# A four-layer transformer kernel whose iteration is written as one list of small steps for each engine, with three FFN layers moved one iteration later

## The chip, the cores and the metric

The kernel runs on one core of a Trainium2 chip. The metric is the device time of one execution in microseconds; lower is better. Times quoted as "before" are the median of three runs, and all rows come from one profiled execution.

## The reference

32 sequences of 256 tokens with 128 features go through four post-norm layers; each is `x = layernorm(x + f(x))`, where f is, in order:

```
attention   softmax attention, 16 heads, rank 64, scores = (x Q)(x K)^T / sqrt(128), out = sum over heads of attn x VO
moe         router softmax over 64 experts, top 8, capacity 64 rows of an expert over all tokens in order,
            routed SwiGLU experts (width 96) + one shared SwiGLU expert
linear      16-head linear attention with elu + 1 feature maps, then Wout and bias
ffn         h = silu(x w1 s1) * (x w2 s2); h = gelu(h h1 sh1); h = gelu(h h2 sh2); out = h w3 s3   (width 512)
```

The capacity is counted over all 8192 tokens in order, so after the first sequences no routed expert has a free row, and only the shared expert counts.

## The kernel before

One sequence is one "batch" index, worked on as a [128 features x 256 tokens] or two [128 tokens x 128 features] tiles. All weights stay in SBUF, split in a high and a low part (`...h`, `...l`, type fp32r); `three` (L531 to L533) makes a product out of three such matmuls. Every step waits for a semaphore of the step that feeds it, and every engine works through its own instructions in the order of the program. PE is TensorE, ACT ScalarE, DVE VectorE, POOL GpSimd, SP the queue that loads and stores.

An iteration of the software pipeline holds three sequences: `a` in attention, `b` in the middle layers (`mid`: layernorm, router, shared expert, routed experts, linear attention), `c` in the FFN. `interleave` walks 18 positions; at each one it emits a part of attention and then what `mid` and `ffn` have for this position, with the same position numbers on all engines. `pipeline` unrolls the first and the last iterations and loops over the rest with `Fori`.

Attention goes over eight pairs of heads. For pair p, `y` (PE, bank Y, six matmuls) makes queries and keys; `y_high` (ACT, L903) and `y_low` (DVE, L1136) split them; `guard` (PE, L567, banks Y and G, in 64-row halves of the array) makes approximate scores, whose `row_max` (DVE, L1142) becomes `negm`; `scores` (PE, L583, banks S) makes the scores, to which `minus_max` (PE, L592) adds the negated maximum; `exponentials` (ACT, L917) writes `Ex`; `weigh` (PE, L623, banks O) multiplies by `V`; `combine` (DVE, L1149 and L1154) divides and adds to `acc`. Guard runs one pair ahead of scores. `v_piece` and `v_copy` make V in the banks S and O before.

In `mid`, `x1` (layernorm 1) is turned and multiplied by the router (`logits`, L738); DVE takes the top 8 and, at the end of a chain of small operations, writes `coef` and `flag` (L1289, L1291). At position 6 PE waits for `coef` before the shared expert's down product (`shared_down`, L759), as both use bank M. Position 7 or 8 is `experts`: each engine reads `flag` and runs the loop over the 64 routed experts, or skips it. Then follow layernorm 2, the linear attention and layernorm 3, whose mean and variance are written at position 17.

In `ffn`, layer one (w1, w2; L820, L821) takes four blocks at positions 1 to 4, each followed by Tanh on ACT and two products on DVE; layer two (h1) and layer three (h2) are two halves of 16 matmuls each (L845, L848; bank F), each followed by Gelu on ACT (L1058), a high part on ACT and a low part on POOL (L445); then the last layer (w3, L857 and L860), a turn (L865), the residual (DVE, L1347), layernorm 4 and the store. ACT has one table of functions with Exp and Tanh and another with Gelu; each switch is an ACT_TABLE_LOAD.

## Time and profile before

| what | value |
|---|---|
| median of three runs | 2300.62 us (2300.42 to 2301.06) |
| the profiled execution's own time | 2299.58 us |
| its span, first to last instruction | 2297.8 us |
| its mean granted TensorE clock | 0.981 of full speed |
| PE / DVE / ACT / POOL busy over the span | 92% / 68% / 60% / 31% |
| PE idle that is put down to a wait, 604.09 to 2158.84 us | 87.2 us in 26 iterations |

The span leaves out 1.8 us of launch and end. Busy time of PE is modelled for each matmul as longer than the distance to the next one, so 92% is the share of time in which some matmul is in the array, and short stalls can hide in it.

### The profile page before, as it was taken

What the parts mean: (1) busy time and instruction counts of PE and PEld (TensorE: products, weight loads), DVE (VectorE), ACT (ScalarE), POOL (GpSimd) and SP (SyncE); (2) the same over time, 40 slices, a digit from 0 to 9 for tenths busy, and PEclk for the clock granted to TensorE, in tenths of its full rate; (3) what the DMA queues carried; (4) which work ended last, traced back from release to release, by engine and by line L of the source; (5) the groups of instructions that cost most, each with busy time, mean ns of one, the idle gap of its engine ahead of it and who ended that gap; (6) DMA issues with size and microseconds to landing.
All of it is one profiled execution on the core that took longest, in us unless ns stands there. A gap on an engine that the chain in (4) does not pass through costs nothing.

```text
span 2297.8 us, 58148 instructions
## 1 busy us (share of the span) xinstructions
PE 2116.6 (92%) x18891; PEld 1955.4 (85%) x18891; DVE 1573.3 (68%) x5213; ACT 1375.0 (60%) x2926; POOL 708.6 (31%) x989
## 2 busy tenths in 40 slices
PE   7898999989999999999999999999999999999875
PEld 6798988989888888888888888888888888888874
DVE  6576767667767776667777777766766777777651
ACT  4465656565666666666666666666666666666643
POOL 3142524333232232222223233222232232323223
PEclk9899999999999999999999999999999999999976
DMA  3130404123000000000000000000000000000000
GB/s 106 58 113 28 138 11 119 52 71 98 7 7 7 7 5 7 7 7 7 7 7 7 7 7 7 7 2 7 7 7 7 7 7 7 7 7 7 4 4 5
DMA packets 54149, 56.54 MB, mean 25 GB/s; under 512 B 5872, under 2 KB 51664, under 8 KB 54096
## 3 DMA queue, kind: packets, MB, share of 16 engines
q1 hardware_dynamic: 44880, 43.26, 6.4%
q10 hardware_dynamic: 9216, 12.59, 1.9%
q8 instruction: 31, 0.51, 0.1%
q14 instruction: 22, 0.18, 0.0%
HBM read 51.63 MB, written 4.19 MB: 24 GB/s over the span
## 4 chain that ended last, share of the span: by engine, by line
PE 73%; DVE 9%; issue 8%; ACT 7%; POOL 1%; DVEq 1%; DMA 0%; POOLq 0%; ACTq 0%; SPq 0%
PE O L623 15%; PE S L583 6%; PE S L592 5%; PE Y L567 4%; PE F L845 4%; PE M L702 4%; PE F L848 4%; PE Y L531 3%; PE S L531 3%; PE Y L533 2%; PE Y L532 2%; PE S L532 2%; PE S L533 2%; DVE yl L1136 2%; DVE negm L1142 2%
## 5 line engine op out<-in xcount | busy, mean ns | idle before, releaser
L623 PE MATMUL O<-V,Ex 128*128 128x129 f32 x4096 | 502.3, 276 | 0.1
L623 PEld LDWEIGHTS O<-V,Ex 128*128 128x128 f32 x4096 | 480.5, 192 | 0.3 <-issue 0.3
L917 ACT ACTIVATE Ex<-S 128x512 f32<-128x512 f32 x512 | 277.5, 594 | 159.9 <-PE S L592 156.1
L1154 DVE SCALAR_TENSOR_TENSOR acc<-O,rden,acc 128x128 f32<-128x128 f32 x960 | 292.7, 347 | 17.1
L1136 DVE TENSOR_TENSOR yl<-Y,yh 128x512 fp32r<-128x512 f32 x256 | 175.8, 687 | 171.3 <-ACT yh L903 170.9
L903 ACT ACTIVATE yh<-Y 128x512 fp32r<-128x512 f32 x256 | 152.2, 595 | 212.7 <-PE Y L533 200.3
L445 POOL TENSOR_TENSOR a2l<-FF,a2h 128x512 fp32r<-128x512 f32 x128 | 161.9, 1275 | 244.8 <-ACT a2h L1081 240.2
L1142 DVE TENSOR_REDUCE negm<-Y 128x2 bf16<-128x512 f32 x256 | 175.8, 687 | 86.3 <-PE G L567 80.3
L1058 ACT ACTIVATE FF<-F,sh 128x256 f32<-128x256 f32 x248 | 104.0, 471 | 187.4 <-PE F L848 187.1
L567 PE MATMUL Y<-yh 64*128 64x256 f32 x512 | 127.8, 329 | 79.1 <-DVE yl L1136 78.7
L567 PEld LDWEIGHTS Y<-yh 64*128 64x128 f32 x512 | 75.4, 184 | 126.0 <-issue 92.0
L1149 DVE RECIPROCAL rden<-O 128x2 f32<-128x2 f32 x512 | 82.5, 161 | 145.7 <-PE O L623 140.5
L445 POOL TENSOR_TENSOR a1l<-wgu_in,a1h 128x384 fp32r<-128x384 f32 x128 | 129.2, 1011 | 149.9 <-ACT a1h L953 149.9
L1142 DVE TENSOR_REDUCE negm<-G 128x2 bf16<-128x512 f32 x256 | 174.0, 680 | 0.0
L531 PE MATMUL Y<-xh,QKh 128*128 128x256 f32 x512 | 153.9, 301 | 20.0 <-issue 10.0
L445 POOL TENSOR_TENSOR a1l<-FF,a1h 128x256 fp32r<-128x256 f32 x128 | 93.9, 734 | 249.2 <-ACT a1h L1053 249.2
L592 PE MATMUL S<-ident_bf,negm 128*128 128x128 bf16 x2048 | 158.9, 220 | 0.0
L583 PE MATMUL S<-yh 64*128 64x256 f32 x1024 | 148.7, 285 | 0.0
L533 PE MATMUL Y<-xh,QKl 128*128 128x256 f32 x512 | 145.2, 284 | 0.0
L583 PE MATMUL S<-yh,yl 64*128 64x256 f32 x1024 | 145.2, 278 | 0.0
L532 PE MATMUL Y<-xl,QKh 128*128 128x256 f32 x512 | 145.0, 283 | 0.0
L583 PE MATMUL S<-yl,yh 64*128 64x256 f32 x1024 | 144.8, 277 | 0.0
(268 smaller groups left out, 6063.2 us busy)
## 6 DMA issues: line engine op xcount, KB each, us to landing
wgu_in<-in_wgu SPq DMA_DIRECT2D x128, 192.0 KB, 2.3
wd_in<-in_wd ACTq DMA_DIRECT2D x64, 192.0 KB, 2.6
xT_in<-in_xT SPq DMA_DIRECT2D x32, 128.0 KB, 2.0
x_res<-in_x SPq DMA_DIRECT2D x32, 128.0 KB, 2.1
out<-yout SPq DMA_DIRECT2D x32, 128.0 KB, 1.8
stage_in<-in_h SPq DMA_DIRECT2D x8, 256.0 KB, 3.2
FF<-in_qk SPq DMA_DIRECT2D x4, 256.0 KB, 4.8
stage_in<-in_vo SPq DMA_DIRECT2D x4, 256.0 KB, 6.2
```

What stands on the lines that cost most here:

```text
L445: nc.gpsimd.tensor_tensor(out, full, hi.bitcast(F32), ALU.subtract).then_inc(done.sem, 1)
L531: mm(out, wh, mh, start=True, stop=False)
L532: mm(out, wh, ml, start=False, stop=False)
L533: return mm(out, wl, mh, start=False, stop=True)
L567: ins = mm((Y, G)[j][:, tc * T:(tc + 1) * T], queries(yh, p, j, t), keys(yh, p, j, every), start=(tc == 0), stop=(tc == TC - 1), skip_grou ...
L583: mm(S[j][:, uc * T:(uc + 1) * T], keys(k_half, p, j, u), queries(q_half, p, j, every), start=(uc == 0 and k_half is yh and q_half is yh), ...
L592: ins = mm(S[j][:, c:c + P], negm[:, p % 2, j, tc:tc + 1].to_broadcast([P, P]), ident_bf[:], start=False, stop=(uc == TC - 1 and tc == TC ...
L623: ins = mm(O[j][:, tc * T:tc * T + D + 1], Ex[:, p % 2, j, c:c + P], V[:, uc, h, :], start=(uc == 0), stop=(uc == TC - 1))
L917: act_do(Ex[:, p % 2, j, :], S[j][:], ACT.Exp, scale=SCALE).then_inc(ex_sb.sem, 1)
L1136: v.tensor_tensor(yl[:, p % 2, :], Y[:], yh[:, p % 2, :].bitcast(F32), ALU.subtract)\
L1142: v.tensor_reduce(negm[:, p % 2, j, :], (Y, G)[j][:].rearrange("p (c u) -> p c u", c=TC), AX.X, ALU.max, negate=True).then_inc(negm_sb.sem, 1)
L1154: ins = v.scalar_tensor_tensor(out=acc[:, tc, :], in0=o[:, tc, 0:D], scalar=rden[:, h % 2, tc:tc + 1], in1=(x_res if h == 0 else acc)[:, t ...
```

## The change

`interleave`, its 18 positions and the helper that chained DVE operations are gone. On each engine one function `iteration(a, b, c, d, more)` lists some 20 to 120 small steps in a fixed order of its own; `at(x, step, ...)` emits a step if that sequence exists. An iteration now holds four sequences: the FFN's layer one stays with `c`; its layers two to four (`hidden1`, `hidden2`, `last_layer`, `ffn_turned`, the residual, layernorm 4 and the store) belong to `d = c - 1` and stand in the front half of the list, among attention's first pairs. `hidden1` and `hidden2` are cut in steps of four matmuls (`n` is the half, `kb` the block of the inner dimension). The last two pairs' `weigh` and the combining with layernorm 1 of a sequence move to the head of the next iteration (`b`). `weigh` is emitted for each head; the two heads of a pair share one reciprocal (`denominators`), for which the two banks O become one tile. `shared_down` waits for the reads of the counts (`cum_read`) and not for `coef`. PE waits for the routed experts one pair later than before. SP's order of loads and stores stays, with the store for `d`. POOL's list is: layernorm 1, `a2_low` 0, `x1_low`, the masked weights, `a2_low` 1, `a3_low` 0 and 1, `routed`, layernorm 4 with the centring and scaling of `d`, `x3_low`, layernorm 2, `x2_low`, `x2_bias`, `key_map`, `query_map`, `a1_low` 0 to 3, layernorm 3. No matmul and no activation is added or taken away. The lists of PE, ACT and DVE (set-up steps of the first iteration left out, indentation cut):

```
-def pipeline(engine, attention, mid, ffn, n):
-    interleave(attention, mid, ffn, 1, 0, None, True)
-    interleave(attention, mid, ffn, 2, 1, 0, True)
-    with engine.Fori(3, n - 1) as i:
-        interleave(attention, mid, ffn, i, i - 1, i - 2, True)
-    interleave(attention, mid, ffn, n - 1, n - 2, n - 3, False)
-    interleave(attention, mid, ffn, None, n - 1, n - 2, False)
-    interleave(attention, mid, ffn, None, None, n - 1, False)
+def pipeline(engine, iteration, n):
+    iteration(1, 0, None, None, True)
+    iteration(2, 1, 0, None, True)
+    iteration(3, 2, 1, 0, True)
+    with engine.Fori(4, n - 1) as i:
+        iteration(i, i - 1, i - 2, i - 3, True)
+    iteration(n - 1, n - 2, n - 3, n - 4, False)
+    iteration(None, n - 1, n - 2, n - 3, False)
+    iteration(None, None, n - 1, n - 2, False)
+    iteration(None, None, None, n - 1, False)
...
-            wait(pe, comb, b, H)
+            wait(pe, comb[1], b, H)
         else:
-            wait(pe, yl_sb, b + 1, 5)
-            wait(pe, negm_sb, b + 1, 10)
-            wait(pe, ex_sb, b + 1, 8)
-            wait(pe, comb, b + 1, 4)
+            wait(pe, yl_sb, b + 1, 6)
+            wait(pe, negm_sb, b + 1, 12)
+            wait(pe, ex_sb, b + 1, 10)
+            wait(pe, comb[1], b + 1, 6)
...
+def iteration(a, b, c, d, more, low=False):
+    at(b, weigh, 6, 0)
+    at(b, weigh, 6, 1)
+    at(d, hidden1, 0, 0, low)
+    at(a, y, 0)
+    at(b, weigh, 7, 0)
+    at(b, weigh, 7, 1)
+    at(d, hidden1, 0, 1, low)
+    at(d, hidden1, 0, 2, low)
+    at(d, hidden1, 0, 3, low)
+    at(a, v_piece, 0)
+    at(a, v_piece, 1)
+    at(d, hidden1, 1, 0, low)
+    at(d, hidden1, 1, 1, low)
+    at(a, v_piece, 2)
+    at(a, v_piece, 3)
+    at(d, hidden1, 1, 2, low)
+    at(a, guard, 0)
+    at(a, v_piece, 4)
+    at(b, x1_turned)
+    at(a, v_piece, 5)
+    at(d, hidden1, 1, 3, low)
+    at(a, y, 1)
+    at(b, logits)
+    at(a, v_piece, 6)
+    at(a, scores, 0)
+    at(a, guard, 1)
+    at(a, minus_max, 0, 0)
+    at(a, minus_max, 0, 1)
+    at(d, hidden2, 0, 0, low)
+    at(a, y, 2)
+    at(a, v_piece, 7)
+    at(d, hidden2, 0, 1, low)
+    at(a, scores, 1)
+    at(a, guard, 2)
+    at(a, minus_max, 1, 0)
+    at(b, shared_gate_up, 0)
+    at(a, minus_max, 1, 1)
+    at(b, shared_gate_up, 1)
+    at(a, y, 3)
+    at(d, hidden2, 0, 2, low)
+    at(d, hidden2, 0, 3, low)
+    at(a, weigh, 0, 0)
+    at(a, scores, 2)
+    at(a, guard, 3)
+    at(a, minus_max, 2, 0)
+    at(a, weigh, 0, 1)
+    at(a, minus_max, 2, 1)
+    at(b, counts)
+    at(d, hidden2, 1, 0, low)
+    at(d, hidden2, 1, 1, low)
+    at(d, hidden2, 1, 2, low)
+    at(d, hidden2, 1, 3, low)
+    at(a, y, 4)
+    at(a, weigh, 1, 0)
+    at(a, weigh, 1, 1)
+    at(a, scores, 3)
+    at(a, guard, 4)
+    at(d, last_layer, 0, low)
+    at(a, minus_max, 3, 0)
+    at(d, last_layer, 1, low)
+    at(a, minus_max, 3, 1)
+    at(a, y, 5)
+    at(d, ffn_turned)
+    at(a, weigh, 2, 0)
+    at(a, weigh, 2, 1)
+    at(a, guard, 5)
+    at(a, scores, 4)
+    at(a, minus_max, 4, 0)
+    at(c, x3_turned)
+    at(b, shared_down)
+    at(a, minus_max, 4, 1)
+    at(b, routed)
+    at(a, y, 6)
+    at(a, weigh, 3, 0)
+    at(a, weigh, 3, 1)
+    at(c, ffn_gate_up, 0, low)
+    at(a, guard, 6)
+    at(a, scores, 5)
+    at(a, minus_max, 5, 0)
+    at(a, minus_max, 5, 1)
+    at(b, x2_turned)
+    at(a, weigh, 4, 0)
+    at(c, ffn_gate_up, 1, low)
+    at(a, y, 7)
+    at(b, keys_values, 0)
+    at(b, keys_values, 1)
+    at(a, weigh, 4, 1)
+    at(c, ffn_gate_up, 2, low)
+    at(b, linear_queries)
+    at(a, guard, 7)
+    at(a, scores, 6)
+    at(b, key_value_sums)
+    at(a, minus_max, 6, 0)
+    at(a, weigh, 5, 0)
+    at(b, linear_values)
+    at(c, ffn_gate_up, 3, low)
+    at(a, minus_max, 6, 1)
+    at(a, weigh, 5, 1)
+    at(b, o1_turned)
+    at(a, scores, 7)
+    at(a, minus_max, 7, 0)
+    at(a, minus_max, 7, 1)
+    at(b, out_projection)
...
+def iteration(a, b, c, d, more, set_up=None):
+    at(d, gelu1, 0)
+    at(a, y_high, 0)
+    at(a, v_copy, 0)
+    at(a, v_copy, 1)
+    at(d, a2_high, 0)
+    at(a, v_copy, 2)
+    at(a, v_copy, 3)
+    at(a, v_copy, 4)
+    at(b, x1_high)
+    at(a, v_copy, 5)
+    at(a, y_high, 1)
+    at(d, gelu1, 1)
+    at(a, exponential, 0, 0)
+    at(a, exponential, 0, 1)
+    at(a, y_high, 2)
+    at(b, router_exp)
+    at(a, v_copy, 6)
+    at(d, a2_high, 1)
+    at(a, v_copy, 7)
+    at(a, exponential, 1, 0)
+    at(b, shared_tanh)
+    at(a, exponential, 1, 1)
+    at(a, y_high, 3)
+    at(d, gelu2, 0)
+    at(a, exponential, 2, 0)
+    at(a, exponential, 2, 1)
+    at(d, gelu2, 1)
+    at(d, a3_high, 0)
+    at(a, y_high, 4)
+    at(d, a3_high, 1)
+    at(a, exponential, 3, 0)
+    at(d, ffn_copy)
+    at(a, y_high, 5)
+    at(a, exponential, 3, 1)
+    at(a, exponential, 4, 0)
+    at(a, exponential, 4, 1)
+    at(c, x3_high)
+    at(b, routed)
+    at(a, y_high, 6)
+    at(c, gate_tanh, 0)
+    at(a, exponential, 5, 0)
+    at(b, x2_high)
+    at(c, gate_tanh, 1)
+    at(a, exponential, 5, 1)
+    at(a, y_high, 7)
+    at(b, keys_values)
+    at(b, keys_exp)
+    at(c, a1_high, 0)
+    at(b, linear_queries)
+    at(c, gate_tanh, 2)
+    at(b, queries_exp)
+    at(c, a1_high, 1)
+    if more:
+        at(a, next_x)
+    at(a, exponential, 6, 0)
+    at(c, gate_tanh, 3)
+    at(a, exponential, 6, 1)
+    at(c, a1_high, 2)
+    at(b, o1_copy)
+    at(a, exponential, 7, 0)
+    at(c, a1_high, 3)
+    at(a, exponential, 7, 1)
...
+def denominators(a, p):
+    wait(dve, av_ps, a, 2 * p + 2)
+    v.reciprocal(rden[:], OO[:].rearrange("p j (c n) -> p j c n", c=TC)[:, :, :, D]).then_inc(rden_sb.sem, 1)
+def combine(a, p, j):
+    h = 2 * p + j
     if h == 0:
         wait(dve, x_ld, a, 16)
+    if j == 0:
+        wait(dve, rden_sb, a, p + 1)
     for tc in range(TC):
-        ins = v.scalar_tensor_tensor(out=acc[:, tc, :], in0=o[:, tc, 0:D], scalar=rden[:, h % 2, tc:tc + 1],
-                                     in1=(x_res if h == 0 else acc)[:, tc, :], op0=ALU.mult, op1=ALU.add)
...
+def iteration(a, b, c, d, more, set_up=None):
+    at(b, denominators, 6)
+    at(b, combine, 6, 0)
+    at(b, combine, 6, 1)
+    at(b, denominators, 7)
+    at(b, combine, 7, 0)
+    at(b, combine, 7, 1)
+    at(b, x1_stats)
+    at(b, spread, 0)
+    at(a, y_low, 0)
+    at(b, x1_ready)
+    at(a, row_max, 0, 0)
+    at(a, row_max, 0, 1)
+    at(b, top_logits)
+    at(a, y_low, 1)
+    at(b, others)
+    at(a, row_max, 1, 0)
+    at(a, row_max, 1, 1)
+    at(b, chosen)
+    at(a, y_low, 2)
+    at(a, row_max, 2, 0)
+    at(b, shared_gate)
+    at(a, row_max, 2, 1)
+    at(a, y_low, 3)
+    at(a, row_max, 3, 0)
+    at(b, shared_hidden)
+    at(b, weight_sum)
+    at(a, denominators, 0)
+    at(a, combine, 0, 0)
+    at(b, weight_inverse)
+    at(a, combine, 0, 1)
+    at(b, places)
+    at(b, liveness)
+    at(a, row_max, 3, 1)
+    at(a, y_low, 4)
+    at(a, denominators, 1)
+    at(a, combine, 1, 0)
+    at(a, row_max, 4, 0)
+    at(a, row_max, 4, 1)
+    at(a, combine, 1, 1)
+    at(b, coefficients)
+    at(d, ffn_sum)
+    at(d, out_stats)
+    at(a, y_low, 5)
+    at(d, spread, 3)
+    at(c, x3_ready)
+    at(a, denominators, 2)
+    at(a, row_max, 5, 0)
+    at(a, combine, 2, 0)
+    at(a, combine, 2, 1)
+    at(a, row_max, 5, 1)
+    at(b, routed)
+    at(b, moe_sum)
+    at(b, x2_stats)
+    at(b, spread, 1)
+    at(a, y_low, 6)
+    at(a, denominators, 3)
+    at(a, combine, 3, 0)
+    at(b, x2_ready)
+    at(c, gated, 0)
+    at(c, glu, 0)
+    at(a, row_max, 6, 0)
+    at(a, combine, 3, 1)
+    at(c, gated, 1)
+    at(c, glu, 1)
+    at(a, row_max, 6, 1)
+    at(a, y_low, 7)
+    at(a, denominators, 4)
+    at(a, combine, 4, 0)
+    at(a, row_max, 7, 0)
+    at(b, head_sums)
+    at(c, gated, 2)
+    at(c, glu, 2)
+    at(a, combine, 4, 1)
+    at(b, linear_den)
+    at(b, linear_inverse)
+    at(b, linear_out)
+    at(a, row_max, 7, 1)
+    if more:
+        at(a, next_x)
+    at(a, denominators, 5)
+    at(a, combine, 5, 0)
+    at(c, gated, 3)
+    at(a, combine, 5, 1)
+    at(c, glu, 3)
+    at(b, attended)
+    at(b, x3_stats)
+    at(b, spread, 2)
```

## Rows read from the trace of the kernel before

**Rows 1.** The page, part 1: busy, share of the span, instructions

```profile
PE 2116.6 (92%) x18891; PEld 1955.4 (85%) x18891; DVE 1573.3 (68%) x5213; ACT 1375.0 (60%) x2926; POOL 708.6 (31%) x989
```

**Rows 2.** Busy time by windows: length, each engine (instructions), PE clock, DMA, GB/s

```profile
604.09:2158.84 1554.75, 1465.63 (x13784) 1355.55 (x13782) 1096.44 (x3563) 965.91 (x1951) 456.31 (x677) 1.00 0.02 6
...
2210.92:2297.80 86.88, 50.84 (x269) 44.64 (x266) 26.19 (x101) 29.89 (x66) 31.17 (x45) 0.69 0.02 6
```

**Rows 3.** PE's waits in that first window: total, times, longest

```profile
PE Y L567 <- DVE yl L1136: 63.9, 52, 1.4
PE M L759 <- DVE coef L1291: 23.3, 26, 0.9
```

**Rows 4.** Timeline, a stalled guard: start, duration, [idle before <-releaser]

```profile
1198.57 0.28 PE L532 MATMUL Y<-xl,QKh 128*128 128x256 f32 x1
...
1198.69 0.28 PE L533 MATMUL Y<-xh,QKl 128*128 128x256 f32 x1
...
1199.01 0.60 ACT L903 ACTIVATE yh<-Y 128x512 fp32r<-128x512 f32 x1 [2.14 <-PE Y L533]
...
1199.64 0.69 DVE L1136 TENSOR_TENSOR yl<-Y,yh 128x512 fp32r<-128x512 f32 x1 [1.14 <-ACT yh L903]
...
1200.46 0.38 PE L567 MATMUL Y<-yh 64*128 64x256 f32 x1 [1.05 <-DVE yl L1136]
```

**Rows 5.** Timeline of PE in an unstalled stretch of the same iteration

```profile
1205.59 0.28 PE L821 MATMUL F<-x3l,w2h 128*128 128x256 f32 x1
1205.80 0.38 PE L567 MATMUL Y<-yh 64*128 64x256 f32 x1
...
1206.02 0.28 PE L567 MATMUL Y<-yh 64*128 64x256 f32 x1
...
1209.33 1.95 PE L623 MATMUL O<-V,Ex 128*128 128x129 f32 x16
1211.03 0.36 PE L820 MATMUL F<-x3h,w1h 128*128 128x256 f32 x1
```

**Rows 6.** Timeline of all engines where coef is written

```profile
1217.55 1.26 POOL L445 TENSOR_TENSOR a2l<-FF,a2h 128x512 fp32r<-128x512 f32 x1 [3.04 <-ACT a2h L1081]
...
1217.78 1.25 DVE L1291 TENSOR_SCALAR coef<-place,wrec 128x64 f32<-128x64 f32 x2
```

**Rows 7.** Timeline of DVE: residual and statistics of layernorm 4

```profile
1247.37 0.42 DVE L1347 TENSOR_TENSOR res_ffn<-F,x 128x256 f32<-128x256 f32 x1
1247.82 0.49 DVE L1161 BATCH_NORM_STATS2 stats<-res_ffn 128x6 f32<-128x128 f32 x2
```

**Rows 8.** Source line of coef: ns min/median/max

```profile
L1291 DVE TENSOR_SCALAR coef<-place,wrec x64: 241/246/1328, 92.2 to 2233.0; 128x64 f32<-128x64 f32 x64
```

**Rows 9.** Instruction groups of ACT in the steady window: busy, mean ns, idle

```profile
L1058 ACT ACT_TABLE_LOAD x52 | 66.7, 1283 | 0.9
L917 ACT ACT_TABLE_LOAD x52 | 66.7, 1283 | 0.9
```

**Rows 10.** Timeline of ACT around a table load

```profile
1214.67 1.28 ACT L1058 ACT_TABLE_LOAD   x1
1215.97 0.84 ACT L1058 ACTIVATE FF<-F,sh 128x256 f32<-128x256 f32 x2
```

**Rows 11.** Source line of the experts' Tanh, 16 for each sequence that has experts

```profile
L962 ACT ACTIVATE FF<-Y x64: 330/331/333, 99.6 to 559.5; 128x192 f32<-128x192 f32 x64
```

**Rows 12.** Timeline of PE near the end

```profile
2273.32 0.58 PE L845 MATMUL F<-a1h,h1h 128*128 128x256 f32 x1 [1.54 <-DVE FF L1342]
...
2291.32 0.69 PE L865 MATMUL F<-ident,fT 128*128 128x128 f32 x2 [0.56 <-ACT fT L1093]
```

**Rows 13.** Timeline of PE after the first iteration

```profile
55.84 4.13 PE L623 MATMUL O<-V,Ex 128*128 128x129 f32 x32
...
67.85 0.55 PE L531 MATMUL Y<-xh,QKh 128*128 128x256 f32 x1 [5.50 <-issue]
```

**Rows 14.** PE's waits in the four expert iterations

```profile
PE Y L531 <- POOL a1l L445: 15.0, 5, 4.0
```


## What it will do

> **What bounds the kernel now.** I read the page first, for the engines' shares: PE is busy 92% of the span, no other engine over 68% [rows 1]. Then I cut the span by windows. From 604.09 to 2158.84 us nothing but plain iterations runs: 26 of them, as the wait on `coef`, one in each, is counted 26 times, so one takes 1554.75 / 26 = 59.80 us, at a granted clock of 1.00 [rows 2, 3]. The third view is PE's list of waits in that window, since an iteration on the bounding engine can shrink only by what that engine waits for. It has two lines: 63.9 us at `guard`, two waits in each iteration, for `y_low`; and 23.3 us at `shared_down` for `coef` [rows 3]. That is 87.2 / 26 = 3.35 us an iteration, 5.6%. All else in an iteration, 56.45 us, is PE at work. The last view is the timeline at one such guard: the last matmul of `y` starts at 1198.69, ACT copies from 1199.01, DVE subtracts from 1199.64, guard starts at 1200.46 [rows 4]. So a pair needs 1.77 us from its last `y` matmul to its guard with ACT and DVE free, and PE had only two turns to put there.
>
> **Part 1, the old waits.** The new list puts weigh 7, hidden1 steps and v-pieces between y(0) and guard(0). One pair of heads of weigh takes 1.70 us [rows 5], so that alone nearly covers the 1.77. On ACT, y_high(0) stands behind gelu1(0), which waits for hidden1's first 16 matmuls; following that through still leaves guard 0 over a microsecond of slack, as four v-pieces and three hidden1 steps lie ahead of it. Between y(6) and guard(6) there is now a whole weigh and a gate_up step, 1.70 + 0.47 us (four 256-column matmuls, 0.12 from start to start [rows 4]). `shared_down` waits for the counts' reads, eight DVE steps ahead of `coef`. I cost all three old waits at 3.35 saved.
>
> **Part 2, new waits.** Laying the four lists side by side with the durations of the steady iteration, I find PE held in three places. (a) Guard 5: y(5) is followed by the turn of `fT` and weigh 2, about 1.9 us, but DVE has `coefficients`, the residual and the statistics of `d` ahead of y_low(5): 1.25 us [rows 6], 0.45 and 0.5 [rows 7]. By these guard 5 comes 0.4 us late. The 1.25 is not all work: the same instruction takes 0.24 at best and 1.33 at worst [rows 8], and here its first half starts while POOL is in a 1.26 us subtraction and ends about when that ends [rows 6]. In the new lists POOL has finished `a3_low` and waits at `routed` for `coef` itself, so nothing stands in its way and (a) may vanish. (b) The last gate_up: DVE takes `head_sums`, then the third block's two products, and PE asks for them 0.4 us early. (c) `linear_queries` waits for three activations on the keys and values, 0.1 us. A fourth place, the first gate_up, has 0.4 us of slack: its `x3_low` is POOL's last step after layernorm 4 of `d`, and `x3_high` on ACT stands behind two exponentials. The sum lies between 0.5 and 0.9; I take 0.9, as the walk left nothing for contention. Bounds: nothing, and 3.35, the old waits over again elsewhere.
>
> The Trainium skill (SBUF — State Buffer, "Who interferes with whom") says that VectorE and GpSimd share one pair of SBUF ports under an exclusive lock. The trace's 0.24 against 1.25 agrees; by that rule (a) is nothing and the sum of waits 0.5, by the row alone 0.9.
>
> **Part 3, switches of PE.** Matmuls are the same in number. Going into 64-row matmuls costs: 0.21 and 0.22 us between starts [rows 5] where 0.12 is usual, about 0.2 in all. Old and new lists have nine such groups each; in the new one two are left for a full-row matmul instead of `minus_max`. I add 0.25 us an iteration; bounds 0 and 0.6.
>
> **Part 4, table loads.** In the old order ACT goes to Gelu twice and back twice in an iteration (52 loads each in 26), 1.28 us each [rows 9]. In the new list exponentials stand between gelu1(1), gelu2(0) and gelu2(1): three and three. That is 2.57 us more on ACT, which was busy 62% of the window [rows 2]. A load starts without waiting for the next activation's input, and that activation follows 1.30 us after the load's start [rows 10]. What hides them: the load before exponential(0,0) ends as its scores arrive; the one before gelu2(0) delays it by 1 us, and hidden2's second half comes 1.4 us after that; the one before exponential(2,0) delays it by 0.8 us, with 3 us until its reader. I cost them at nothing; if they showed in full, 2.57 us.
>
> The Trainium skill (ScalarE: Activation LUTs, "Rules for kernel authors") wants functions grouped by table, all of one set before the next, which speaks against this change. By that page's 2.66 us a switch, drain included, the two would be 5.3 us an iteration, an estimate; the trace shows 1.30 each.
>
> **Part 5, the rest.** One reciprocal for two heads takes eight of 16 off DVE; nothing on PE waits for it, so nothing, 0.1 at most. The store of `d` keeps its place on SP behind the experts' loads and `x_res`; its reader, POOL's `centre`, comes an iteration later: nothing.
>
> **Part 6, ends of the pipeline.** 31 iterations carry attention besides the first one: 26 plain, four with experts (16 Tanh of this kind for each [rows 11]), one last. The drain gets an iteration more. From the last sequence's weigh 6 to the end it takes 86.88 us now [rows 2]. In the new order layers two to four of sequence 30 stand in front of layer one of sequence 31, on PE and in bank F. Layers two to four alone take 2291.32 - 2273.32 = 18 us to the turn [rows 12] and 1 more to the statistics. About 3 of these 19 run beside layernorm 3, and the linear attention ahead is freed of them, some 4: I add 12. Bounds 5 and 22 (19 and two loads). At the front, weigh 6 and 7 of sequence 0, 4 us, now come after the 5.5 us that PE loses at the branch [rows 13], where they stand beside y(0) and the v-pieces: 2 off, bounds -5 and +3. On entering the experts PE waits 15.0 us in four iterations for the first low part of a weight [rows 14]; fewer steps of ACT stand ahead of it: 2 off, bounds -6 and +4.
>
> **Sum.** An iteration: 59.80 - 3.35 + 0.25 + 0.9 = 57.6, that is 2.2 less, times 31 = 68. Span: 2297.8 - 68 + 12 - 2 - 2 = 2238. The profiled execution took 1.8 more than its span, and the median lies 1.0 above that: 2240.6; I say 2240. No change means within 0.2%, 4.6 us, about what this kernel's measurement can tell.
>
> **Rivals.**
> 1. The waits move. PE is fed by in-order lists, DVE is busy 42 us of an iteration [rows 2], and one late instruction delays all behind it. For it: four places within half a microsecond of holding PE. Against: more steps lie between a step and its reader than before. With 2.6 us of waits left, an iteration takes 59.3: 16 off, 8 net of the ends, so 2293.
> 2. All waits go. Matmuls' ends are modelled (0.28 us where the next starts after 0.12 [rows 4]), so each of the three old waits may be some 0.1 longer than listed. If 3.35 were 3.65 and the new waits were zero, an iteration takes 56.4: 3.4 times 31 = 105, net 97, so 2204.
> 3. The tables, on the other side. If the two further loads come to lie on the path, at exponential(0,0) and gelu2(0), so that the next scores and hidden2 wait on PE, 2.57 us times 31 = 80 come back: 2320. It decides from 1.9 us an iteration on, where the 60 net are eaten up. Against it: but for the first, each load leaves its reader some slack.
>
> The Trainium skill's rule on tables, above, would come out in this way.
>
> **Chances.** Forecast 0.52, rivals 0.20, 0.15, 0.13. Faster: 0.52 + 0.15 + 0.16 of the first rival = 0.83; same 0.04, the rest of that; slower 0.13. The range goes from 2204, rival 2's time, to 2290, just under rival 1's; it leaves out rival 3 and the far parts of 1 and 2, some 0.2. The forecast's own range is 2218 to 2262 (waits of 0.2 to 1.6).
>
> **What would show it.** Logits every 57.6 us in the plain stretch; PE's waits under 1 us an iteration, at guard 5 and the last gate_up; six table loads an iteration, with no exponential that holds PE; `coef` at about 0.25 us; a drain some 12 us longer, at a clock as low as now (0.69 [rows 2]). Wrong would be waits of 2 us or more in the plain stretch, or PE held by `Ex` or Gelu behind a load.

## The result, and the profile after

The changed kernel takes 2211.15 us at the median of four runs (2208.52 to 2211.96), beside 2300.52 for the kernel before on the same chip. The ratio is 0.961, 95% interval 0.9595 to 0.9625: 3.9% faster, where 2.6% was forecast. The profiled execution took 2211.96 us with a span of 2210.2. Of the kernels below one, that with a drain list of its own, has runs that spread over 2.2%; its ratio is formed from the four shorter of its six.

The page's part 1, to set beside [rows 1]:

```profile
PE 2123.5 (96%) x18891; PEld 1958.4 (89%) x18891; DVE 1476.9 (67%) x4957; ACT 1432.2 (65%) x2982; POOL 714.3 (32%) x989
```

Windows, with the columns of [rows 2]: 26 plain iterations from logits to logits, then from the last logits to the end:

```profile
583.39:2063.11 1479.72, 1470.76 (x13782) 1359.89 (x13781) 1015.43 (x3354) 1017.74 (x2002) 461.25 (x677) 1.00 0.03 8
2120.26:2210.22 89.96, 53.10 (x270) 44.75 (x270) 20.08 (x79) 33.79 (x73) 33.14 (x44) 0.68 0.02 5
```

PE's waits in the first of these windows:

```profile
PE Y L560 <- DVE yl L1301: 6.2, 27, 0.2
```

An iteration now takes 1479.72 / 26 = 56.91 us, 2.89 less than before. Of the two old lines of [rows 3] that on `coef` is gone, and that of the guards has fallen from 63.9 us to 6.2. One listed wait is left, 0.23 us an iteration at a guard.

By logits marks, the 87.6 us of span went like this: the stretch ahead of the first logits 79.80 to 77.06 (-2.7), the four intervals with experts 524.3 to 506.3 (-18.0), the 26 plain ones -75.0, the last interval 61.2 to 57.2 (-4.1), and from the last logits to the end 77.8 to 90.0 (+12.2). The forecast had -2, -10.8, -57.2, -2.2 and +12.

Which guard waits, and for what, is in the timeline of one iteration, on ACT, DVE and PE:

```profile
1210.16 0.83 ACT L1148 ACTIVATE FF<-F,sh 128x256 f32<-128x256 f32 x2
1212.34 1.28 ACT L1011 ACT_TABLE_LOAD   x1 [1.35 <-PE S L585]
1213.64 1.09 ACT L1011 ACTIVATE Ex<-S 128x512 f32<-128x512 f32 x2
1214.61 0.60 ACT L998 ACTIVATE yh<-Y 128x512 fp32r<-128x512 f32 x1
...
1215.25 0.69 DVE L1301 TENSOR_TENSOR yl<-Y,yh 128x512 fp32r<-128x512 f32 x1 [1.81 <-ACT yh L998]
...
1216.07 0.38 PE L560 MATMUL Y<-yh 64*128 64x256 f32 x1 [0.23 <-DVE yl L1301]
```

gelu1(1) ends at 1210.99. The load for exponential(0,0) could run then. It starts 1.35 us later, when the scores arrive, so load and exponentials stand ahead of y_high(2), and guard 2 is late. No other load of the iteration shows this: of the 78 loads of each kind in the window, those for the exponentials were idle for 35.9 us in all, 35.0 of it for scores, which is 1.35 in each of 26 iterations.

The source line of `coef` (least, median and longest ns):

```profile
L1457 DVE TENSOR_SCALAR coef<-place,wrec x64: 243/246/252, 94.7 to 2127.4; 128x64 f32<-128x64 f32 x64
```

And the timeline of DVE and PE where the forecast put its largest new wait, at guard 5:

```profile
1230.64 0.41 DVE L1457 TENSOR_SCALAR coef<-place,wrec 128x64 f32<-128x64 f32 x2
...
1232.40 0.67 DVE L1301 TENSOR_TENSOR yl<-Y,yh 128x512 fp32r<-128x512 f32 x1
...
1233.22 0.38 PE L560 MATMUL Y<-yh 64*128 64x256 f32 x1
```

`coef` takes 252 ns at worst, where [rows 8] had 1328. y_low(5) ends at 1233.07, 0.15 us ahead of its guard.

### The profile page after: what moved, and what is told of

The parts are those of the page before. It is cut to its first block, busy times and chain, and to the rows that moved or that the text cites. A ratio compares the mean times of both kernels' runs of the same rounds, so it can differ in the third digit from the quotient of the medians.

```text
span 2210.2 us, 58290 instructions
## 1 busy us (share of the span) xinstructions
PE 2123.5 (96%) x18891; PEld 1958.4 (89%) x18891; DVE 1476.9 (67%) x4957; ACT 1432.2 (65%) x2982; POOL 714.3 (32%) x989
## 4 chain that ended last, share of the span: by engine, by line
PE 87%; issue 5%; DVE 4%; ACT 2%; POOL 1%; DMA 0%; ACTq 0%; POOLq 0%; SPq 0%; PEld 0%; DVEq 0%; PEldq 0%
PE OO L615 20%; PE S L576 8%; PE S L585 6%; PE F L814 5%; PE F L817 5%; PE M L671 4%; PE Y L560 4%; PE Y L522 3%; PE Y L524 3%; PE Y L523 3%; PE S L522 3%; PE S L523 2%; PE S L524 2%; PE OO L522 2%; PE OO L524 2%
## 5 line engine op out<-in xcount | busy, mean ns | idle before, releaser
L615 PE MATMUL OO<-V,Ex 128*128 128x129 f32 x4096 | 525.5, 278 | 8.1 <-issue 5.8
L615 PEld LDWEIGHTS OO<-V,Ex 128*128 128x128 f32 x4096 | 488.5, 193 | 12.2 <-issue 8.6
L1011 ACT ACTIVATE Ex<-S 128x512 f32<-128x512 f32 x512 | 297.5, 594 | 202.8 <-PE S L585 199.6
L1324 DVE SCALAR_TENSOR_TENSOR acc<-OO,rden,acc 128x128 f32<-128x128 f32 x960 | 281.7, 344 | 9.4 <-DVE rden L1313 0.3
L585 PE MATMUL S<-ident_bf,negm 128*128 128x128 bf16 x2048 | 184.8, 221 | 0.0
L576 PE MATMUL S<-yh 64*128 64x256 f32 x1024 | 162.5, 311 | 0.0
L585 PEld LDWEIGHTS S<-ident_bf,negm 128*128 128x128 bf16 x2048 | 123.4, 98 | 33.7
```

Of the source, the lines that this page charges most:

```text
L576: mm(S[j][:, uc * T:(uc + 1) * T], keys(k_half, p, j, u), queries(q_half, p, j, every), start=(uc == 0 and k_half is yh and q_half is yh), ...
L585: ins = mm(S[j][:, c:c + P], negm[:, p % 2, j, tc:tc + 1].to_broadcast([P, P]), ident_bf[:], start=False, stop=(uc == TC - 1 and tc == TC ...
L615: ins = mm(O[j][:, tc * T:tc * T + D + 1], Ex[:, p % 2, j, c:c + P], V[:, uc, h, :], start=(uc == 0), stop=(uc == TC - 1))
L1011: act_do(Ex[:, p % 2, j, :], S[j][:], ACT.Exp, scale=SCALE).then_inc(ex_sb.sem, 1)
L1324: v.scalar_tensor_tensor(out=acc[:, tc, :], in0=O[j][:, tc * T:tc * T + D], scalar=rden[:, j, tc:tc + 1], in1=(x_res if h == 0 else acc)[: ...
```

## The experiments

Twelve kernels, each compared with the kernel before on its chip; six start from before, six from the changed kernel. "Plain iteration" is always the mean of the 26 intervals from logits to logits in the profiled execution.

**One old wait at a time, on the kernel before.** First the wait for `coef`:

```diff
-                    wait(pe, coef_sb, b)          # shared_down
+                    wait(pe, cum_read, b)
...
-                    v.tensor_tensor(taken[:], tot, taken[:], ALU.add)
+                    v.tensor_tensor(taken[:], tot, taken[:], ALU.add).then_inc(cum_read.sem, 1)
```

> The kernel before with one edit: shared_down waits for the counts' reads instead of coef. The forecast's account, that each old wait has a cause of its own and is worth what it lists: the 0.90 us at shared_down goes and nothing takes its place, 0.9 times 29 iterations = 26 us off the 2300.5, 2274 us; the two guards' waits stay at 2.46 us an iteration. The rival, that waits move along the in-order lists: the 0.9 comes back at the next guard, its wait grows to above 2 us, and the time stays within 5 us of 2300.

Measured: 2265.46, ratio 0.9853 (0.9837 to 0.9869), plain iteration 58.65. PE's waits in its 26 plain iterations, one line where [rows 3] have two:

```profile
PE Y L568 <- DVE yl L1137: 64.0, 52, 1.4
```

The guards' waits are what they were (64.0 beside 63.9), so nothing moved. But the iteration lost 1.15 us where 0.90 was listed: this stall of PE cost a quarter of a microsecond beside its listed wait.

Then guard 1:

```diff
+                    if p == 0:                    # PE, scores part
+                        scores(a, p)
                     if p + 1 < HP:
                         guard(a, p + 1)
-                    scores(a, p)
+                    if p > 0:
+                        scores(a, p)
...
-                    y_high(a, 1)                  # ACT, start part
                     for n in range(4, 6):
                         v_copy(a, n)
+                    y_high(a, 1)
```

> The kernel before with two neighbours swapped at the first pair of heads: on PE scores(0) ahead of guard(1), on ACT v_copy 4 and 5 ahead of y_high(1). The scores' twelve matmuls then stand between y(1) and its guard, some 1.3 us of cover more, with the same number of iterations in flight. By the forecast's account the 1.05 us that guard(1) lists goes in all 31 iterations: 33 us off, 2268 us. By the rival (the waits move): scores(0) waits instead for v_copy, or y(2) for row_max(1), and less than 10 us is gained.

Measured: 2274.85, ratio 0.9894 (0.9878 to 0.9911), plain iteration 59.05, 0.75 less. Guard 1 is gone from the list (36.6 us in 26 waits stay, those of guard 6), but not its whole wait: its first matmul starts 0.42 us after the scores' last one starts, where 0.12 is usual, and 0.15 of that is idle, too short for the list. Most of the 1.05 us came, not all.

Then guard 6:

```diff
                     if p + 2 < HP:                # ACT, values part
                         y_high(a, p + 2)
+                    if p == LATE:
+                        exponentials(a, p)
...
-                    if p + 2 < HP and p != LATE:  # DVE, values part
+                    if p + 2 < HP:
                         y_low(a, p + 2)
```

(With it, the two LATE steps that stood there on the other side of y_high and of the combines are dropped.)

> The kernel before with y_high(6) on ACT ahead of the exponentials of pair 4 and of the table load in front of them, and y_low(6) on DVE ahead of the combines of pair 3. The trace of before shows 1.28 us of load and 1.09 us of exponentials between the last gelu and y_high(6), and guard(6) waiting 1.41 us for what comes after. If that load and the exponentials are what guard(6) waits for, guard(6) waits for nothing, scores(5) waits some 0.3 us for the exponentials that are now 0.6 us later, and 1.1 times 31 = 34 us go: 2266 us. If it was the two turns' worth of cover that lacked, as the forecast had it for both guards, nothing on ACT helps and the time stays near 2300.

Measured: 2291.79, ratio 0.9966 (0.9954 to 0.9979), plain iteration 59.58, 0.22 us less instead of 1.1. PE's waits in the window:

```profile
PE Y L567 <- DVE yl L1136: 43.0, 52, 1.1
PE M L759 <- DVE coef L1289: 23.6, 26, 0.9
PE S L583 <- ACT Ex L917: 8.5, 26, 0.3
```

Still 52 waits at guards: guard 6 no longer waits, but guard 7 now does (0.60), and scores 5 wait 0.33 for the exponentials. Here the wait did move, one pair of heads down the list. That guard 6 itself no longer waits, with PE's list as it was, says what held it. The trace of before shows it too:

```profile
1232.32 0.28 PE L533 MATMUL Y<-xh,QKl 128*128 128x256 f32 x1
1232.43 1.95 PE L623 MATMUL O<-V,Ex 128*128 128x129 f32 x16
...
1232.78 1.28 ACT L917 ACT_TABLE_LOAD   x1
1234.07 1.09 ACT L917 ACTIVATE Ex<-S 128x512 f32<-128x512 f32 x2
1235.05 0.60 ACT L903 ACTIVATE yh<-Y 128x512 fp32r<-128x512 f32 x1
...
1236.50 0.38 PE L567 MATMUL Y<-yh 64*128 64x256 f32 x1 [1.41 <-DVE yl L1136]
```

PE had a whole weigh and six more matmuls there, some 2.5 us of cover. But y_high(6) starts 2.73 us after y's last matmul, where [rows 4] have 0.32: a table load and two exponentials stand ahead of it, and DVE waits 0.45 us for it.

The three edits together, as they stand above:

> The three edits together on the kernel before: counts, guard 1, guard 6. FFN layers two to four stay where they are, four table loads an iteration, no further iteration in the drain. If the old waits are three local causes that add up: 26 + 33 + 34 = 93 us off, 2207 us, an iteration of about 56.8 us, as short as the whole change's 56.9, and the end after the last logits not longer than before's 77.8. If the deeper pipeline is what takes the waits away, the edits move them, an iteration stays above 58.5 us and the time above 2260.

Measured: 2232.53, ratio 0.9706 (0.969 to 0.9722), plain iteration 57.69. The three single gains, 1.15 + 0.75 + 0.22 = 2.12, are what the three together give, 2.11. From the last logits to the end it takes 77.2 us, as before. Three local edits reach three quarters of the whole change (66 of 89 us), not all of it.

A fourth edit on top of the three, at guard 7:

```diff
+                    if p == 5:                    # ACT, values part, on the three edits
+                        y_high(a, p + 2)
                     between()
-                    if p + 2 < HP:
+                    if p + 2 < HP and p != 5:
                         y_high(a, p + 2)
```

> The kernel before with the three edits and, on ACT, y_high(7) ahead of the three steps on the linear queries, where the trace of the three edits shows a new wait of 0.60 us at guard(7); also an exponential's two waits in the other order. If that wait is local too, an iteration falls from 57.69 by 0.6 to 0.85 us to 56.9, with no further stage in the pipeline and before's own drain: 2206 to 2213 us, level with the whole change. If it moves on again, the time stays near 2232.

Measured: 2247.62, ratio 0.9779 (0.9765 to 0.9793), plain iteration 58.15: slower than without the edit (with which an exponential's two waits also change places). PE's waits with the three edits, then with the fourth:

```profile
PE Y L568 <- DVE yl L1140: 15.7, 26, 0.6
PE S L584 <- ACT Ex L921: 8.5, 26, 0.3
```

```profile
PE F L861 <- POOL a2l L446: 11.5, 26, 0.4
PE S L584 <- ACT Ex L921: 8.5, 26, 0.3
```

y_high(7) in front delays the queries' exponential on ACT, so POOL's query map (0.48 us later behind the key map), so POOL's a3 low halves behind it, and the last layer waits. The listed waits add up to less than with the three edits, 20.0 us beside 24.2, and yet the iteration is 0.45 us longer. Laid beside each other, the starts of the matmuls show why: 0.67 us is won at guard 7, 1.01 is lost at the last layer, in two waits of which the shorter one, 0.11, is not listed, and 0.13 at the key-value sums. A moved wait came back on another engine, as a larger one.

**The cover between y and its guard, in the changed kernel.**

```diff
-                at(a, y, 6)
                 at(a, weigh, 3, 0)
                 at(a, weigh, 3, 1)
+                at(a, y, 6)
                 at(c, ffn_gate_up, 0, low)
```

> The changed kernel with weigh 3 moved ahead of y(6) on PE, so that only the first gate_up step stands between y(6) and guard(6); the other engines' lists stay. The cover theory (forecast, part 1: from the last y matmul to its guard ACT and DVE need 1.77 us): gate_up covers some 0.8 us of it, guard(6) lists a wait of about 1 us in each iteration, 1.2 with what a stall costs beside its listed wait (the two earlier runs: 0.90 listed was worth 1.15, 0.23 and 0.11 were worth 0.74), 37 us in 31 iterations, 2248 us. If the deeper pipeline leaves slack everywhere, the late guard is caught up within the iteration: under 5 us, 2211 to 2216.

Measured: 2243.32, ratio 0.9755 (0.9741 to 0.9769), plain iteration 57.81. PE's waits at guards are 32.5 us in 52 waits, 0.23 of an iteration's 1.25 at guard 2 as without the edit, so 1.02 at guard 6. Moving one weigh step costs a third of the whole change's gain: at this guard the new order stands on the cover between y and guard.

**The table loads.** Which wait of an exponential stands ahead of the load:

```diff
-                wait(act, s_ps, a, 2 * p + j + 1)
                 wait(act, av_ps, a, 2 * p + j - 3)
+                wait(act, s_ps, a, 2 * p + j + 1)
```

> The changed kernel with the two waits of an exponential in the other order (first for its buffer, then for its scores). The trace after shows the one wait left in an iteration, 0.23 us at guard(2), behind y_low(2), y_high(2), two exponentials and a table load of 1.28 us that starts only when the scores of exponential(0,0) are there; the other two loads of that kind do not wait for scores. If the order of the waits is what holds this load, it starts right behind gelu1(1), is over when the scores come, and guard(2) waits for nothing: 0.23 times 28 iterations = 6 us, 2205 us. If the load waits for the scores in any case, nothing changes: 2211.

Measured: 2194.77, ratio 0.9547 (0.9534 to 0.956): 16 us faster than the changed kernel, not 6. The same stretch of ACT in its timeline:

```profile
1199.45 0.83 ACT L1148 ACTIVATE FF<-F,sh 128x256 f32<-128x256 f32 x2
1200.30 1.28 ACT L1011 ACT_TABLE_LOAD   x1
1201.60 1.09 ACT L1011 ACTIVATE Ex<-S 128x512 f32<-128x512 f32 x2
1203.03 0.60 ACT L998 ACTIVATE yh<-Y 128x512 fp32r<-128x512 f32 x1 [0.35 <-PE Y L524]
```

The windows row of its 26 plain iterations:

```profile
580.91:2041.17 1460.26, 1460.26 (x13782) 1357.71 (x13781) 1012.62 (x3354) 1023.34 (x2002) 460.90 (x677) 1.00 0.02 7
```

The load starts right behind the gelu, y_high(2) waits for nothing but its y, and PE is busy for the whole window: 56.16 us an iteration with no wait at all. Laying PE's 530 matmuls of an iteration beside each other in the two kernels, the starts differ at two places only: by 0.54 us at guard 2, where 0.23 was listed, and by 0.20 at guard 6, where the changed kernel's list has no wait. Its timeline has one there, too short for the list: the last gate_up matmul ends at 1238.69, and the guard starts at 1238.81.

```profile
1238.41 0.28 PE L803 MATMUL F<-x3l,w2h 128*128 128x256 f32 x1
1238.81 0.38 PE L560 MATMUL Y<-yh 64*128 64x256 f32 x1
```

This version beats both kernels. Its profiled execution, 2189.93 us, is the shortest of five, 22 us below the changed kernel's, and the plain iterations make 19 of these. The other four end between 2192.53 and 2196.72; no trace shows where they lose that.

It also shortened ACT's program, and one more thing went with that. From the changed kernel's list of ACT's waits in the plain window, the two lines without a releaser, and that of the Gelu behind the first:

```profile
ACT FF L1148 <- PE F L817: 53.2, 26, 3.8
ACT L1148 <- issue: 47.7, 25, 2.1
ACT yh L998 <- issue: 13.1, 26, 0.6
```

and from the list with the waits swapped, where the line at the load is gone:

```profile
ACT FF L1148 <- PE F L817: 100.6, 26, 3.9
ACT yh L998 <- issue: 5.3, 26, 0.2
```

The instruction queue in the same window (packets, MB, share), in the changed kernel:

```profile
q14 instruction: 127, 1.04, 0.2%
```

and with the waits swapped:

```profile
q14 instruction: 1, 0.01, 0.0%
```

In the changed kernel ACT stood for some 1.9 us at the head of nearly every iteration. Some five packets of instructions came in each iteration, one of them within that stall. With the waits swapped the stall is gone, and one packet comes in all. At that place the stall cost nothing: the Gelu behind it still waited 2.0 us for PE.

The last line of each list is y_high(6), behind the branch around the experts: ACT stands there for 0.50 us in the changed kernel and for 0.20 with the waits swapped, and y_high(6) starts 0.30 us earlier behind x3_high in all 26 iterations. No table load and no exponential stands between. So the 0.54 us at guard 2 is the load's order, and the 0.20 at guard 6 goes with how ACT's instructions are issued, not with the load.

Now the price of all loads, in the changed kernel and in the kernel before, by the same edit:

```diff
-ACT.Gelu, scale=scales[:, f:f + 1])
+ACT.Tanh, scale=scales[:, f:f + 1])
```

> The changed kernel with Tanh in the place of Gelu in FFN layers two and three, so ACT needs no table load in an iteration; the output is another one. It prices the six loads (7.7 us of ACT an iteration). The forecast, that they cost nothing on the path, corrected by the one wait that the trace shows behind a load: 6 us in the steady iterations and some 5 us of loads in the drain, 2200 us. The rival, that the two further loads are on the path: 2.57 times 31 = 80 us, 2131.

Measured: 2186.60, ratio 0.9507 (0.9492 to 0.9521), plain iteration 56.16, the same as with the waits swapped. The matmul starts differ from the changed kernel's at the same two guards, by the same 0.54 and 0.20 us. This kernel too is free of ACT's packets in the plain iterations (one in all), and its y_high(6) stands for 0.20 us, though its exponentials keep the old order of waits. So all six loads, 7.7 us of ACT, cost the changed kernel at most 0.75 us an iteration: 0.54 is the one load in the wrong place, and 0.20 goes with the instructions.

On the kernel before:

> The kernel before with Tanh in the place of Gelu: the price of its four loads an iteration; the output is another one. If guard(6) waits behind the load of 1.28 us ahead of exponentials(4), 1.28 times 31 = 40 us and some 3 us in the drain go, 2258 us. If the loads of before were all hidden, as the forecast had it: 2300, less a few us of the drain.

Measured: 2280.29, ratio 0.9917 (0.9901 to 0.9932), plain iteration 59.28: the four loads of before cost 0.51 us an iteration, not 1.28, and not nothing. They are in what guard 6 waits for: the guards' waits fell from 63.9 to 49.8 us, which is 0.54 an iteration, and guard 6 moved by just that.

Fewer loads, by an order that groups them:

```diff
                 at(a, y_high, 3)
-                at(d, gelu2, 0)
                 at(a, exponential, 2, 0)
                 at(a, exponential, 2, 1)
+                at(d, gelu2, 0)
                 at(d, gelu2, 1)
```

> The changed kernel with gelu2(0) moved on ACT behind the exponentials of pair 2, right ahead of gelu2(1): four table loads an iteration instead of six, as a grouping by table asks for. The forecast's view (loads are hidden, lateness is not): the second half of hidden2 on PE waits for gelu2(0) to free bank F, by the trace after some 2.1 us (exponentials(2) would end at 1223.0, load and gelu end 2.1 us later, PE asks at 1223.0), 2.1 times 31 = 65 us, 2276 us. If the two loads are what counts, 2.57 us of ACT an iteration are saved and the time falls below 2205.

Measured: 2333.58, ratio 1.0149 (1.0135 to 1.0164), slower than before the change. PE's wait in its 26 plain iterations:

```profile
PE F L814 <- ACT FF L1148: 70.0, 26, 2.7
```

Windows around one such wait, and of a late iteration:

```profile
1204.00:1217.00 13.00, 10.68 (x109) 9.59 (x106) 7.69 (x24) 9.37 (x17) 1.71 (x2) 1.00 0.00 0
1217.00:1222.00 5.00, 4.39 (x24) 4.39 (x25) 0.50 (x1) 1.33 (x5) 0.00 (x0) 0.66 0.00 0
1222.00:1227.00 5.00, 5.00 (x54) 4.66 (x53) 3.52 (x11) 3.88 (x7) 2.52 (x2) 1.00 0.00 0
...
2121.40:2181.10 59.70, 56.68 (x533) 52.39 (x532) 39.04 (x129) 36.69 (x75) 17.77 (x27) 1.00 0.02 5
```

The wait is 2.69 us; the iterations are 61.2 us on the mean, 4.3 longer. The clock column says where the rest went: behind the wait the granted clock is 0.66 for five microseconds, the matmuls there start 0.21 us apart instead of 0.12 (the lower level, 1.2 GHz), and then it is 1.00 again. In the late iteration shown, the clock stays at 1.00 and the same wait makes the iteration some 2.8 us longer.

The Trainium skill (ScalarE: Activation LUTs, "Rules for kernel authors") asks for functions grouped by table. Here the traces go the other way: with two loads fewer an iteration takes 4.3 us more, as these two loads were hidden and the lateness of gelu2(0) was not. A grouping that leaves gelu2(0) in time was not tried.

**POOL beside the coefficients.**

```diff
             def routed(b):                        # POOL
+                pool.wait_ge(livemax_sb.sem, livemax_sb.value(b))
+                nc.gpsimd.tensor_tensor(stage_in[:, 0:2, :].rearrange("p a n -> p (a n)"),
+                                        VOh[:, 0:1024].bitcast(F32), VOl[:, 0:1024].bitcast(F32), ALU.add)\
+                    .then_inc(scratch_sb.sem, 1)
                 wait_alone(pool, coef_sb, b, 1, const_sb)
```

> The changed kernel with one further addition on POOL, 128x1024 of two constant tiles into the staging buffer, started as livemax is there, so that it runs beside the coefficients on DVE. If POOL's tensor work is what stretched coef to 1.25 us in before, its two instructions take 1.0 us or more again, where they take 0.41 together now. By the forecast's walk guard 5 is then late by 0.4 us (the trace after shows y_low(5) ending 0.13 us ahead of guard(5), and DVE idle for 0.48 us behind the coefficients): 0.4 times 31 = 12 us, 2223 us. If POOL does not matter to DVE here, coef stays at 0.41 and the time at 2211; if coef is stretched but the lists have slack, the time stays at 2211 with a long coef.

Measured: 2216.38, ratio 0.9636 (0.9621 to 0.9651), plain iteration 57.04, 0.13 longer. POOL's addition and the coefficients in the timeline of one iteration:

```profile
1175.16 2.43 POOL L436 TENSOR_TENSOR stage_in<-VOh,VOl 128x1024 f32<-128x1024 f32 x1
...
1176.66 1.15 DVE L1461 TENSOR_SCALAR coef<-place,wrec 128x64 f32<-128x64 f32 x2
```

The pair takes 1.15 us. The first of the two carries it (990 ns at most, 240 at least) and ends about when POOL ends; the second ends some 0.2 us later, as in [rows 6]. Guard 5 starts 0.13 us later, and that is all that an iteration loses. So POOL's work beside it is what stretches `coef`; the price was set three times too high.

The Trainium skill (SBUF — State Buffer, "Who interferes with whom") has VectorE and GpSimd share a pair of ports; this run agrees for the coefficients, 0.41 to 1.15 us.

**The drain.** On top of the swapped waits, the drain's second iteration (layer one of 31, layers two to four of 30) gets a list of its own on each engine; PE's, with x3_turned into bank Y behind the first half of hidden1, and gate_up in banks G and S0:

```diff
-    iteration(None, None, n - 1, n - 2, False)
+    both(n - 1, n - 2)
...
+            def both(c, d, low=False):
+                for n in range(2):
+                    for kb in range(KB):
+                        hidden1(d, n, kb, low)
+                    if n == 0:
+                        x3_turned(c)
+                ffn_gate_up(c, 0, low)
+                ffn_gate_up(c, 1, low)
...
+                ffn_gate_up(c, 2, low)
+                ffn_gate_up(c, 3, low)
```

> The changed kernel with an exponential's waits in the other order (2194.8 alone) and a list of its own for the drain's iteration that holds layer one of sequence 31 and layers two to four of sequence 30: the two are interleaved, layer one in banks Y, G and S0, and its layernorm's output in x1, so that it need not wait for bank F. In the trace after, layer one of 31 starts at 2176.4 on PE, 17 us after its layernorm could run, and hidden1 of 31 at 2185.5, 11.6 us behind the turn of 30. If the +12 of the drain is this serial order in one bank, hidden1 of 31 starts right behind the turn of 30: 10 to 13 us off, 2182 to 2185 us. If ACT and POOL, which both chains share, set the pace, less than 4 us.

Measured: 2452.30, the median of six from 2419.49 to 2473.30, ratio 1.0586 (1.0539 to 1.0633), far slower than any other version. Its last stretch did what was expected; its plain iterations, whose steps are those of the swapped waits, did not. The windows rows from the last logits to the end and of the 26 plain iterations:

```profile
2370.95:2450.67 79.72, 49.01 (x270) 42.09 (x270) 20.19 (x79) 33.46 (x73) 33.08 (x44) 0.73 0.02 6
592.78:2313.64 1720.86, 1537.86 (x13782) 1428.88 (x13781) 1016.99 (x3354) 1022.56 (x2002) 460.11 (x677) 0.94 0.03 8
```

PE's waits in the plain window:

```profile
PE OO L637 <- issue: 122.5, 19, 7.1
PE Y L544 <- issue: 60.5, 20, 3.5
```

The instruction queue in it:

```profile
q8 instruction: 176, 2.88, 0.7%
```

From the last logits to the end it is 79.7 us instead of 89.9: the drain's +12 was indeed the serial order in one bank, and 10.2 of it can be had back. But in the plain iterations PE stood for 183 us without a releaser, up to 7.1 at a time, at two points of the list, while 176 packets of instructions came (2.88 MB; the other versions have one or none on this queue in the plain iterations). In each of the 39 stalls at least one such packet comes. That is 7.0 of the 10.0 us by which its plain iteration, 66.19, is longer than with the waits swapped; the granted clock is 0.94 there instead of 1.00.

## Why the prediction was right, and where it was not

Faster was right, and in the main for the reason given: PE's old waits went. That other work between a product and its reader is what took them away holds for guard 1, and not for guard 6, as step 1 says. The 2211 us lie inside the stated range, though 7 us below the forecast's own. By its steps:

1. **The old waits.** Right that all three go, and the run with weigh 3 moved shows that cover keeps guard 6 free in the new order. Wrong in the cause of guard 6's old wait: the step took [rows 4], a guard with ACT and DVE free and little cover, for both. Guard 6 had some 2.5 us of cover, more than the 1.77 needed, but a table load and two exponentials ahead of y_high(6). Putting them behind it took the wait away with no more cover, and without loads the wait fell by 0.54. In the new order no load stands there. The term was also mis-sized. With the floor of 56.16 us measured, 59.80 + 0.25 - 3.35 = 56.70 was 0.54 too high. The matmul starts split this: PE's nine steps into 64-row groups take 4.57 us an iteration before and 1.98 with the waits swapped, 2.59 less where the guards list 2.46, and shared_down was worth 1.16 where it lists 0.90. So the old waits were worth some 3.75, and the switches of PE cost some 0.1 instead of 0.25. Rival 2 had named the first, at 3.65.
2. **The new waits, 0.9.** This step failed in its places. Guard 5, the last gate_up and linear_queries do not wait; `coef` takes 0.25 us with POOL out of its way, as the step's own proviso said, and even with POOL beside it guard 5 loses 0.13 and not 0.4. (The step set 0.24 us, one instruction, beside 1.25, which is two; two take 0.41 when undisturbed.) What PE does lose, 0.74 us with 0.23 listed, is at guards 2 and 6, which the walk had not named. That this is near 0.9 is luck.
3. **The table loads, "a load starts without waiting for the next activation's input".** Not so at exponential(0,0): of its two waits, that on the scores stood ahead of the load. This is the one load that the forecast had called safe because it "ends as its scores arrive", and it makes the 0.54 us at guard 2. PE held behind a load was one of the forecast's own signs of being wrong, and it came, in small. For the other loads the step holds, and rival 3's 2.57 us did not come: all six together cost at most 0.75.
4. **The ends.** The drain came out at +12.2 (12 forecast), the front at -2.7 (2 forecast). What was missed is the other side of the drain's account: in the second interval with experts PE has some 42 matmuls fewer than before (the windows of that interval count 971 and 1014), hidden2 and the last layer of a sequence that now come an iteration later, 5 us at 0.12 each. By this count that is most of the 7 us by which the intervals with experts came out below the forecast; no run tested it. A further stage adds its work at the end, but takes it away at the front.
5. **Rival 1** lost here, but is real in this code: on the kernel before, the repair of guard 6 gave back four fifths of what it won, at scores 5 and guard 7, and the next repair lost time. Local edits reached 57.69 us an iteration, the new order 56.91, the new order with one wait moved 56.16.

The sum, against 2238: the 26 plain iterations 17.8 lower (0.69 each: 0.54 the floor, the rest the waits), the intervals with experts 7.2, the last one 1.9, the front 0.7, the drain 0.2 higher; 27.4 of the 27.8.

## What to carry to other kernels

Find for each wait of the engine that sets the pace what stands ahead of its producer on the producer's engine, a table load among it, and change that; then look where the wait went, as in full lists some repairs move it and some don't. A hidden load is free and a late producer is not, so count what is late and not what is loaded. When a stage is added to a pipeline, write both ends: what the drain gains, the fill loses.

## What the runs showed of the hardware that was not expected

- Two waits ahead of an activation that needs a table: the load ran between them. With the wait on the scores first, it started 1.35 us late in each iteration; with it second, at once.
- A wait of TensorE that went altogether was worth more than it listed: 1.16 us for 0.90 at shared_down, 1.48 for 1.41 at guard 6 of the kernel before, 0.54 for 0.23 at guard 2 of the changed one. A listed wait begins at a matmul's modelled end, 0.28 us after its start, and an undisturbed next one starts after 0.12. A wait that only changed its length was worth what it listed: 0.54 for 0.54 at guard 6 without the loads of before, 0.90 for 0.91 at guard 6 with weigh 3 moved. A wait of 2.69 us cost 4.3 where the granted clock fell behind it.
- Packets of instructions come in every plain iteration in some versions and hardly ever in others, with 1.9 us of idle ACT an iteration in the changed kernel and 7 us of idle PE in the one with its own drain list, though the steps of that one's loop were the same as in a version without. Which property of the program decides (its length, or where the loop lies in it) was not tried. The Trainium skill (Runtime: NRT & Kernel Launch, "Instruction fetch mechanics") says that a branch taken to a target outside the pages held makes the engine wait for a fetch; that fits packets of 2.88 MB / 176 = 16 kB beside PE's idle time (ACT's are of 8 kB), and no run here shows more.
